# A vision tower: the CLS value in another bank, context 0 ahead of the CLS norm, late slots on VectorE

### Which function is being tuned?

```python
h = patchify(x, 16) @ W + b                     # (16, 64, 192), patch_dim 768
h = concatenate([cls_tok, h], axis=1)           # (16, 65, 192)
h = h + attention(layernorm(h))                 # 12 heads of 16, causal, scale 1/4
h = h + soft_moe(layernorm(h))                  # 8 experts x 4 slots
...
def soft_moe(X):
    Xn = l2_normalize(X, axis=-1)
    logits = einsum('bmd,dnp->bmnp', Xn, l2_normalize(slot_params, axis=1) * scale)
    D = softmax(logits, axis=1)                          # over the tokens
    C = softmax(logits.reshape(b, m, n * p), axis=2)     # over the 32 slots
    slots = einsum('bmd,bmnp->bnpd', Xn, D)
    H = gelu(einsum('bnpd,ndh->bnph', slots, W_down) + b_down)
    Y = einsum('bnph,nhd->bnpd', H, W_up) + b_up
    return einsum('bnpd,bmnp->bmd', Y, C)
```

### What was edited?

The CLS value's matmuls write `t_ps` in place of `w_ps`, so they no longer wait for the CLS key's copy out of `w_ps`; the wait moves to VectorE, which reads them. The turn of pair 2's first norm goes to `w_ps`. The CLS sum and the last operation of the CLS second norm go from VectorE to GpSimd, and the statistics and factor of that norm come later in VectorE's order, behind context 0. Embedding 1 is cut in four and two chunks, with the turn of norm 0 between them, in place of four filler matmuls; embedding 3 is cut in two and four chunks, the first two ahead of projection 0. At the end the turned dispatch weights and the slots of late pair 0 go from ScalarE to VectorE, three filler matmuls go, and the order of the last products changes: all CLS products come behind the slot outputs, three of them behind all token outputs.

```diff
--- before.py
+++ after.py
@@ -211,6 +211,7 @@
             return o_ps if p == PAIRS - 2 else q_ps
 
         in_next, in_a, in_b, in_c, in_d = (sem(n) for n in ("in_next", "in_a", "in_b", "in_c", "in_d"))
+        cls_v_done = sem("cls_v_done")
         in_first, in_wt = [sem("in_first_0"), sem("in_first_1")], [sem("in_wt_0"), sem("in_wt_1")]
         const_a, idle_ready, ones_ready, zeros_ready = (
             sem(n) for n in ("const_a", "idle_ready", "ones_ready", "zeros_ready"))
@@ -273,11 +274,13 @@
 
 
         PACKED = 2
-        WAIT_INPUTS, WAIT_COPY, WAIT_NORM2, WAIT_DISP = 15, 4, 14, 3
+        WAIT_INPUTS, WAIT_NORM2 = 15, 14
+
+        FIRST_CHUNKS, AHEAD_CHUNKS = 4, 2
         IDENT, POWERS, GROUP_MASK, CAUSAL, BLOCKS, EXPERT_MASK, CONSTANTS = 2, 5, 8, 12, 15, 18, 23
         LN1_STEPS, LN2_STEPS = 4, 6
 
-        names = ("stats mean var_eps rstd ln ln_turned ln_t key_ps key v_ps v v_biased v_turned v_t wo_ps attn h".split()
+        names = ("stats mean var_eps rstd ln ln_turned ln_t key_ps key v v_biased v_turned v_t wo_ps attn h".split()
                  + [f"norm2_{i}" for i in range(1, LN2_STEPS + 1)] + "xn xn_turned xn_t".split())
         CLS = {name: i + 1 for i, name in enumerate(names)}
         names = "logits max exp inv comb turned rows".split()
@@ -411,6 +414,15 @@
                     pool.wait_ge(cls_step, CLS["attn"])
                 pool.tensor_tensor(h_all[:, p, :], h_all[:, p, :], cls_attn[:, :], ALU.add).then_inc(hbo_ready, 1)
 
+            def cls_residual():
+                pool.wait_ge(cls_step, CLS["attn"])
+                pool.tensor_tensor(cls_h[:, :], cls_attn[:, :], cls_in, ALU.add).then_inc(cls_step, 1)
+
+            def cls_norm2():
+                pool.wait_ge(cls_step, CLS["h"] + LN2_STEPS)
+                pool.tensor_scalar(cls_xn[:, :], cls_h[:, :], c2_mv[:, 0:1], c2_s[:, 5:6], ALU.subtract, ALU.mult)\
+                    .then_inc(cls_step, 1)
+
             def norm2_powers(p):
                 power(ln2_s[p % 2][:, 2:4], ln2_s[p % 2][:, 0:2], powers[:, 1:3], ln2_step[p % 2], LN2_STEPS * (p // 2) + 3)
 
@@ -441,10 +453,12 @@
             power(slot_ss[:, :, :], slot_ss[:, :, :], halves[:, :, :], slot_step, 2)
             pack_weights()
             norm1_power(2)
+            cls_residual()
             residual(0)
             power(c2_s[:, 2:4], c2_s[:, 0:2], powers[:, 1:3], cls_step, CLS["norm2_3"])
             residual(1)
             residual(2)
+            cls_norm2()
             for t in range(1, PAIRS - 1):
                 norm2_powers(t - 1)
                 relative(t - 1)
@@ -497,8 +511,7 @@
                 last.then_inc(cls_step, 1)
 
             def cls_value():
-                pe.wait_ge(cls_step, CLS["key"])
-                two_chunks(w_ps[:, 0:D], lambda k: cls_ln_t[0:DC, k, :], lambda k: w_v[0:DC, k, :]).then_inc(cls_step, 1)
+                two_chunks(t_ps[:, 0:D], lambda k: cls_ln_t[0:DC, k, :], lambda k: w_v[0:DC, k, :]).then_inc(cls_v_done, 1)
 
             def cls_projection():
                 pe.wait_ge(in_c, 16)
@@ -544,21 +557,22 @@
                     if done is not None:
                         last.then_inc(done, 1)
 
-            def embedding(p, bank, first=False):
+            def embedding(p, bank, first=False, chunks=slice(0, PC)):
                 if not first:
                     pe.wait_ge(in_next, 16 * p)
                 if p == 2:
-                    pe.wait_ge(ln1t_ready, 1)
-                if p > 2:
+                    pe.wait_ge(cls_step, CLS["v"])
+                if p > 3:
                     pe.wait_ge(ln1t_ready, p)
                 x = xt_first if first else xt_next
-                for c in range(PC):
+                for c in range(chunks.start, chunks.stop):
                     for i, part in enumerate(PC_PARTS):
                         if first and c == part.start:
                             pe.wait_ge(in_wt[i], 16)
                             pe.wait_ge(in_first[i], 16)
                     last = mm(bank[:, 0:D], x[:, c, :], wt[:, c, :], start=c == 0, stop=c == PC - 1)
-                last.then_inc(tok_done, 1)
+                if chunks.stop == PC:
+                    last.then_inc(tok_done, 1)
 
             def turn_norm1(p, bank):
                 norm1_wait(pe, p)
@@ -734,7 +748,7 @@
                 packed_queries_and_keys(t + 1)
                 if t >= 2:
                     turn_weights(t - 2)
-                embedding(t + 2, t_ps)
+                embedding(t + 2, t_ps, chunks=slice(AHEAD_CHUNKS if t == 1 else 0, PC))
                 if t == 1:
                     cls_turned(cls_xn, "xn_turned")
                 turn_norm2(t - 1, o_ps)
@@ -805,9 +819,9 @@
             embedding(0, t_ps, True)
             pe.wait_ge(const_a, IDENT)
             turn_biases()
-            embedding(1, o_ps)
+            embedding(1, o_ps, chunks=slice(0, FIRST_CHUNKS))
             turn_norm1(0, t_ps)
-            keep_clock(WAIT_COPY, q_ps)
+            embedding(1, o_ps, chunks=slice(FIRST_CHUNKS, PC))
             pe.wait_ge(bias_rows, 1)
             cls_turned(cls_ln, "ln_turned")
             pe.wait_ge(in_b, 16)
@@ -829,7 +843,9 @@
             masks(1)
             scores(1)
             turn_context(0, o_ps)
-            turn_norm1(2, t_ps)
+            pe.wait_ge(cls_step, CLS["attn"])
+            turn_norm1(2, w_ps)
+            embedding(3, t_ps, chunks=slice(0, AHEAD_CHUNKS))
             projection(0, o_ps)
 
             for t in range(1, PAIRS - 2):
@@ -865,7 +881,6 @@
             turn_late_disp(1)
             slot_inputs(PAIRS - 3)
             turn_late_disp(0)
-            keep_clock(WAIT_DISP, q_ps)
             late_inputs(1)
             late_inputs(0)
             for p in range(4):
@@ -873,20 +888,17 @@
             pe.wait_ge(late_slots_ready[0], 1)
             pe.wait_ge(late_slots_ready[1], 1)
             hidden_units(range(EARLY_IMAGES, B))
-            turn_late_comb()
             for p in SUMMED:
                 tokens_ahead(p)
+            turn_late_comb()
             biases_ahead(2)
-            cls_outputs(0)
             slot_outputs(2)
             slot_outputs(3)
-            token_outputs(4)
-            token_outputs(5)
-            cls_outputs(1)
-            token_outputs(6)
-            token_outputs(7)
-            cls_outputs(2)
-            cls_outputs(3)
+            cls_outputs(0)
+            for p in range(4, PAIRS):
+                token_outputs(p)
+            for c in range(1, GROUPS):
+                cls_outputs(c)
 
         @block.vector
         def _(dve):
@@ -921,8 +933,9 @@
                    .then_inc(cls_step, 1)
 
             def cls_values():
-                dve.wait_ge(cls_step, CLS["v_ps"])
-                dve.tensor_copy(cls_v[:, :], w_ps[:, 0:D]).then_inc(cls_step, 1)
+                dve.wait_ge(cls_v_done, 1)
+                dve.wait_ge(cls_step, CLS["key"])
+                dve.tensor_copy(cls_v[:, :], t_ps[:, 0:D]).then_inc(cls_step, 1)
                 dve.wait_ge(in_d, 16)
                 dve.wait_ge(cls_step, CLS["v"])
                 dve.tensor_tensor(cls_vb[:, :], cls_v[:, :], b_v, ALU.add).then_inc(cls_step, 1)
@@ -947,17 +960,14 @@
             def cls_output():
                 dve.wait_ge(cls_step, CLS["wo_ps"])
                 dve.tensor_tensor(cls_attn[:, :], w_ps[:, 0:D], b_o, ALU.add).then_inc(cls_step, 1)
-                dve.wait_ge(cls_step, CLS["attn"])
-                dve.tensor_tensor(cls_h[:, :], cls_attn[:, :], cls_in, ALU.add).then_inc(cls_step, 1)
+
+            def cls_statistics2():
                 dve.wait_ge(cls_step, CLS["h"])
                 norm2_mean(c2_bn, c2_mv, cls_h[:, :], cls_step, CLS["h"])
                 norm2_variance(c2_mv, c2_s, cls_step, CLS["h"])
 
             def cls_norm2():
                 norm2_factor(c2_s, cls_step, CLS["h"])
-                dve.wait_ge(cls_step, CLS["h"] + LN2_STEPS)
-                dve.tensor_scalar(cls_xn[:, :], cls_h[:, :], c2_mv[:, 0:1], c2_s[:, 5:6], ALU.subtract, ALU.mult)\
-                   .then_inc(cls_step, 1)
 
             def cls_largest_logit():
                 dve.wait_ge(cc_step, CC["logits"])
@@ -1118,6 +1128,8 @@
 
             def slot(t):
                 largest_scores(t)
+                if t == 1:
+                    cls_norm2()
                 residual_and_mean(t - 1, o_ps)
                 subtract_largest(t, 0)
                 variance(t - 1)
@@ -1233,8 +1245,8 @@
             cls_output()
             norm1(2)
             normalise_context(0, o_ps)
+            cls_statistics2()
             spread_values(1)
-            cls_norm2()
             for t in range(1, PAIRS - 2):
                 slot(t)
 
@@ -1270,15 +1282,17 @@
             late_slot_weights(0)
             turned_late_disp(1)
             slot_biases(0)
+            turned_late_disp(0)
             slot_biases(1)
             late_slots(1)
+            late_slots(0)
             late_token_weights(0)
             late_token_weights(1)
```

(22 more changed lines are left out.)

### Where does the old version spend its time?

One profiled execution on the slowest core, in us unless ns is written; L12 is line 12 of the kernel. 1 busy time (PEld: TensorE's weight loads), 2 busy tenths in 40 slices (PEclk: granted clock), 3 DMA queues, 4 the chain that ended last, 5 costly groups with the idle time before them and its releaser, 6 DMA issues.

```text
span 101.6 us, 3308 instructions
## 1 busy us (share of the span) xinstructions
PE 94.8 (93%) x1240; PEld 81.3 (80%) x1240; DVE 76.4 (75%) x279; ACT 53.7 (53%) x171; POOL 35.0 (34%) x75
## 2 busy tenths in 40 slices
PE   5899989998899999999999999999989799799991
PEld 3498877996797889989889998989877489488750
DVE  5626617959988898897878889887998886787441
ACT  3202360750368348465935855594681759668630
POOL 5714389017323704442280345146122003900000
PEclk9999999999999999999999999999999999999999
DMA  2999810023005000400040040000000000000044
GB/s 57 340 343 279 273 44 6 0 37 127 0 0 141 20 0 3 155 10 0 15 147 0 3 134 27 0 0 6 0 0 6 3 0 6 0 3 0 0 171 149
DMA packets 2608, 6.37 MB, mean 63 GB/s; under 512 B 304, under 2 KB 1088, under 8 KB 2592
## 3 DMA queue, kind: packets, MB, share of 16 engines
q1 hardware_dynamic: 2272, 5.76, 17.8%
q10 hardware_dynamic: 320, 0.41, 1.1%
HBM read 5.36 MB, written 0.80 MB: 61 GB/s over the span
## 4 chain that ended last, share of the span: by engine, by line
PE 72%; DVE 8%; issue 7%; POOL 4%; DMA 4%; ACT 3%; POOLq 0%; DVEq 0%; ACTq 0%
PE t_ps L560 13%; PE k_ps L574 6%; PE k_ps L472 5%; PE s_ps L619 5%; PE s_ps L607 4%; PE o_ps L472 4%; PE q_ps L472 4%; DMA xt_first<-xt 4%; PE o_ps L632 3%; PE o_ps L467 3%; PE s_ps L593 2%; PE o_ps L560 2%; POOL ln_s L385 2%; DVE s_max L1012 2%; PE w_ps L472 2%
## 5 line engine op out<-in xcount | busy, mean ns | idle before, releaser
L385 POOL TENSOR_TENSOR ln_s<-ln_s,powers 128x2 f32<-128x2 f32 x8 | 5.7, 714 | 27.6 <-DVE ln_s L938 27.6
L560 PE MATMUL t_ps<-wt,xt_next 128*128 128x192 f32 x72 | 12.7, 326 | 0.0
L560 PEld LDWEIGHTS t_ps<-wt,xt_next 128*128 128x128 f32 x72 | 11.6, 190 | 0.0
L1347 ACT ACTIVATE probs<-s_sub 128x260 f32<-128x260 f32 (+1 forms) x17 | 8.5, 509 | 3.4 <-DVE s_sub L1018 3.2
L385 POOL TENSOR_TENSOR ln_rstd<-ln_rstd,powers 128x1 f32<-128x1 f32 x8 | 4.5, 560 | 14.2 <-DVE ln_rstd L1054 14.2
L1018 DVE TENSOR_TENSOR s_sub<-s_ps,s_max 128x260 f32<-128x260 f32 (+1 forms) x17 | 8.7, 530 | 0.1
L1012 DVE TENSOR_REDUCE s_max<-s_ps 128x12 f32<-128x780 f32 x8 | 7.7, 967 | 0.7 <-PE s_ps L607 0.7
L1360 ACT ACTIVATE probs_t<-s_ps 128x512 f32<-128x512 f32 (+2 forms) x14 | 6.9, 493 | 1.1 <-PE s_ps L619 1.0
L574 PE MATMUL k_ps<-pb,ln_t 96*64 96x96 f32 x128 | 7.0, 252 | 0.4 <-ACT k_heads L1337 0.4
L619 PE MATMUL s_ps<-ident,probs 128*128 128x128 f32 x48 | 6.9, 278 | 0.4 <-ACT probs L1347 0.4
L574 PEld LDWEIGHTS k_ps<-pb,ln_t 96*64 96x64 f32 x128 | 5.5, 136 | 1.9 <-issue 1.3
(11 more groups left out here) (275 smaller groups left out, 237.7 us busy)
## 6 DMA issues: line engine op xcount, KB each, us to landing
xt_next<-xt SPq DMA_DIRECT2D x7, 384.0 KB, 3.1
pc<-pack_c SPq DMA_DIRECT2D x1, 769.0 KB, 8.5
wt<-wtok SPq DMA_DIRECT2D x2, 288.0 KB, 4.2
pb<-pack_b SPq DMA_DIRECT2D x1, 432.0 KB, 7.6
xt_first<-xt ACTq DMA_DIRECT2D x2, 192.0 KB, 4.4
out_tok<-h_all SPq DMA_DIRECT2D x1, 384.0 KB, 4.0
out_tok<-h_all SPq DMA_DIRECT2D x2, 192.0 KB, 2.0
pa<-pack_a SPq DMA_DIRECT2D x1, 194.5 KB, 4.8
```

What stands on the lines that cost most here:

```text
L385: pool.tensor_tensor(dst, src, exponents, ALU.pow).then_inc(step, 1)
L560: last = mm(bank[:, 0:D], x[:, c, :], wt[:, c, :], start=c == 0, stop=c == PC - 1)
L1347: act.activation(probs[p % 2][:, r].rearrange("p r m j -> p (r m j)"), s_sub[:, r].rearrange("p r h j -> p (r h j)"), ACT.Exp, scale=SM_SC ...
```

### What were the times without the change?

| | |
|---|---|
| time, median of 3 | 103.45 us (103.34 to 105.11) |
| the profiled execution's own time | 103.47 us |
| its span | 101.6 us |
| TensorE (PE) busy | 94.8 us, 93% |
| VectorE (DVE) busy | 76.4 us, 75% |
| ScalarE (ACT) busy | 53.7 us, 53% |
| GpSimd (POOL) busy | 35.0 us, 34% |
| TensorE's share of the chain that ended last | 72% |
| granted TensorE clock | 1.0 of full |
| embedding 1 in that chain (12 matmuls, two for each of 6 chunks) | 8.32 us, 2.19 us long |
| filler before the CLS turn in that chain | 10.78 us, 0.44 us long |
| CLS sum on VectorE | 23.06 us, 0.36 us long |
| CLS second norm's last operation on VectorE | 26.55 us, 0.38 us long |
| Gelu on ScalarE at the end | 94.66 us, 0.45 us for two |

### What happened to the run time?

Faster: a run takes 1.1% less time than it did.

The changed kernel takes 102.6 us (median of five, 102.17 to 104.06), the kernel before 103.45 us. The ratio of their times is 0.9892, with a 95% interval of 0.9853 to 0.9931: about 1.1 us (0.0108 x 103.45) less, with 0.4 us of uncertainty to either side. It is taken from the fast executions alone, without the slow ones of 104.06 us and, before, 105.11 us. The profiled execution took 102.6 us with a span of 100.9 us.

What follows compares the result with a forecast made beforehand. TensorE was taken to bound the kernel, its middle slots untouched, with VectorE setting pair 0's second norm. From 103.45 us, 0.2 us came off at the start and 0.2 at the end: about 103.05 us, range 102.4 to 103.7.

Steps and rivals of the forecast that it cites:

- Three waits of TensorE fall away: At the start, TensorE loses waits of 0.36 us (CLS value), 0.43 us (context 0) and 0.25 us (its turned form).
- So of the 0.8 us, 0.2 remain.: At pair 0's second norm, VectorE's chain leaves 0.2 us of TensorE's 0.8 us lead by mid slot 1.
- VectorE's term: At the start, VectorE loses CLS operations of 0.36 and 0.38 us but waits some 0.7 us for the context's matmuls.
- about 1 us: TensorE's wait before the turn of pair 0's second norm, 0.15 us before, grows to about 1 us.
- the two waits for the context: At the start, TensorE's waits of 0.43 us for context 0 and 0.25 us for its turned form fall away.
- the queries come about 0.2 us later: At the start, cut embedding 1 delays the queries about 0.2 us: two chunks run where 0.44 us of filler stood.
- Net 0.2 us: At the end, hidden units come 0.6 us earlier, a 0.32 us weight-load wait goes, a CLS product costs about 0.4 us.
- within 2%: Whole kernel: time within 2% of before, chance 0.93; faster by over 2% 0.04, slower 0.03.

Runs made afterwards that it cites:

- start part alone: Kernel before plus CLS value's bank, context 0 ahead of the CLS norm, two CLS operations on GpSimd, both embeddings in parts: ratio 0.9904, 102.43 us.
- end part alone: Kernel before plus late pair 0 on VectorE, end filler gone, last products and token sums in the new order: ratio 0.9920, 102.64 us.

### Why the direction was right and the size was not

**Main cause.** The change shortened TensorE's way at both ends.

At the start 0.82 us come off between the first queries and the turn (the transposition on TensorE) of pair 0's second norm, and they divide without a rest. 0.63 us come from the CLS value's matmuls, which no longer wait for the copy of the CLS key (from the queries to pair 0's values 4.02 us before, 3.39 with this move alone; with this move alone taken back out of the change 3.91, and 3.28 in the change). 0.11 us come from the cut of embedding 1, behind which the first eight matmuls of the queries take 0.88 us and not 1.00; the change with embedding 1 whole needs 18.81 us up to the turn, not 18.70. The last 0.08 us are VectorE's, between the CLS output and the turn (8.29 us before, 8.21 after). That the 0.63 us last up to the turn needs the relief of VectorE: with the CLS value's move alone only 0.38 us of them did.

At the end 0.57 us come off between the turn of the last second norm and the CLS output's sum, and they hang on the order of the last products: with the old order put back, and the Gelu's table still loaded early, the stretch takes 11.61 us, instead of 11.00 with the change and 11.57 before.

The kernel with the start part alone took 0.9904 of the time before, the one with the end part alone 0.9920, the whole 0.9892. With the CLS value's move alone the kernel took 103.07 us, with it taken back out of the change 102.89.

**The forecast of 103.05 us, 0.4 us less, had the direction and less than half of the size.** The change took about 1.1 us off, and the time of 102.6 us lay low in the range of 102.4 to 103.7. Three terms of its sum were mis-sized: the wait ahead of the CLS value at 0.36 us, the cut of embedding 1 at a cost of 0.2 us, and the new order of the last products, of which it counted a net 0.2 us.

**Wrong: "Three waits of TensorE fall away: 0.36 us ahead of the CLS value, ...".** The wait was sized by its idle time alone, and it was worth 0.63 us. The rest, 0.27 us, lies in the group behind it: the same four matmuls add 0.92 us to the chain of waits when they follow a wait and 0.65 us when they follow other matmuls. Behind the wait their first weight load starts together with their first matmul, at 14.54 us; with the value's move alone it starts 0.10 us ahead of it (14.56 and 14.66), while the group before is still in work until 14.83. The Trainium skill, page "Perfetto Trace Analysis", section "Tensor Engine Instruction (MATMUL, LD_WEIGHTS)", says that the end of a TensorE instruction in a profile is estimated and not observed. The trace agrees as far as it can show it: counted by starts alone, the value's group comes 0.53 us sooner after the turn in front of it (0.76 us before, 0.23 with the value's move alone) and the next group 0.10 us sooner after that (0.85 and 0.75 us), together 0.63 us.

**Wrong: "So of the 0.8 us, 0.2 remain."** The forecast does not say of what the 0.2 us are made; its own terms give them as 0.36 us for the CLS value, less 0.2 for the later queries, plus 0.04 for VectorE (0.36 + 0.38 - 0.7). Measured, these three are 0.63, 0.11 gained in place of 0.2 lost, and 0.08 us. VectorE's term was read rightly, but for a pause of 0.21 us at 30.08 us, before the change, where it waits for GpSimd. The two operations given to GpSimd are nearly used up by a pause that ends with the context's matmuls, at 23.39 us: from the end of the CLS output at 22.28 us to the next operation at 23.41 VectorE did 0.38 us of work and lost 0.75 (0.16 us of waiting for GpSimd, 0.26 by which the norm of pair 2 took longer, 0.33 of waiting for TensorE). What was mis-sized is all on TensorE, ahead of the CLS output, and VectorE moves with it: the CLS output came 7.21 us after pair 0's values began, before and after alike (22.67 - 15.46 and 21.92 - 14.71).

That TensorE's wait at the turn became 1.03 us, where "about 1 us" was forecast, is luck. TensorE was ready for the turn at 30.81 us before (30.96 - 0.15) and at 29.10 after (30.13 - 1.03), so it was ahead by 1.7 us and not by 0.8, and it kept 0.8 us of that and not 0.2. That the two waits for the context (0.43 and 0.25 us) would not reach the time, but turn into this wait, fits: in the 0.82 us there is no part left for them. They were not taken back alone.

The relief of VectorE is needed all the same. The CLS value's move alone kept only 0.38 of its 0.63 us up to the turn, and the rest of the start part without it brings 0.20 us (19.32 against 19.52 us), but the two together bring 0.82 us.

**Wrong for this pair of profiles: "the queries come about 0.2 us later".** They came at 11.44 us before and at 11.43 after. The forecast has four of six chunks end 0.65 us before the norm. By the trace of the kernel before the whole embedding ended at 10.50 us, 0.19 after the norm's last operation (9.93 + 0.38 us); four chunks, 0.65 us less, end 0.46 us before it. So the cut also saves the 0.19 us by which TensorE was late for the turn. How much it costs or saves hangs on when the inputs arrive. In two profiles with early inputs it cost 0.24 us, as forecast (queries at 11.28 us with the end part alone, where the embedding is whole, and at 11.52 with the start part alone, where it is cut, the norm ending at 10.14 and 10.17). With late inputs it saved: from the start of embedding 1 to the queries it took 2.78 to 2.98 us where the whole embedding takes 3.10. In the time neither shows: the ratio is 0.9894 with the embedding whole and 0.9892 with it cut, to 0.004.

**Wrong: the end's "Net 0.2 us".** It was said that an earlier table hands over the hidden units 0.6 us earlier, that a weight load then no longer waits 0.32 us for them, and that the CLS product moved behind them costs 0.4 us. The first is right: counted from the last turn, the table's load starts 1.10 us earlier and the spread hidden units are done 0.70 us earlier (7.69 us before, 6.99 after). The second is not: with the old order and early hidden units the load has the same 0.32 us of idle time, and the stretch takes 11.61 us. The third is not either: moving 0.43 us of work from before the hidden units to behind them costs nothing in itself, because the sum stays. It brings the slot outputs 0.49 us nearer to the last turn (7.80 us before, 7.31 after), and this uses the early table: the load of their weights starts at 93.97 us, and the hidden units are done at 93.98. Hidden units as late as before (7.69 us from the last turn) would have let this load start 0.7 us later, which is an estimate from these rows; the new order with the late table was not run. So the early table alone is worth nothing, and it is argued, not shown, that the new order needs it.

What the forecast put at nothing is that the same products take less time in the new order. The chain of waits before, from the slot outputs on:

```profile
95.63 0.85 PE o_ps L771 x4
...
97.13 0.36 PE t_ps L792
97.49 0.16 PE t_ps L792
97.65 0.43 PE s_ps L799 x2
98.08 0.36 PE s_ps L792
98.45 0.15 PE s_ps L792
98.61 0.77 PE s_ps L799 x4
```

and after:

```profile
94.30 0.65 PE o_ps L785 x4
...
95.60 0.43 PE s_ps L813 x2
96.03 0.36 PE t_ps L806
96.39 0.16 PE t_ps L806
96.55 0.16 PE s_ps L806
96.71 0.15 PE s_ps L806
96.88 1.09 PE s_ps L813 x6
```

The first slot outputs take 0.65 us where they took 0.85 behind a CLS product, the four token outputs 0.83 us in one row where they took 1.03 in two, and the four CLS products 1.52 us where they took 1.63: 0.51 us for the same work. The filler's 0.33 us bring 0.12 more, since the matmuls of late pair 0 behind it then wait 0.21 us for their turned weights, and 0.05 us are lost where the turn of the combining weights moved. This makes the 0.57 us.

**Right.** The middle slots did not move (56.87 and 56.86 us), neither end got slower, and the change stayed within 2%. The clock stayed at its full level (1.0 granted) with seven filler matmuls fewer.

**Lost behind the engines.** The engines finish 1.4 us earlier in the profiles, and the span of the profiled execution is only 0.7 us shorter. There the last token store's issue took 1.30 us instead of 0.33, and the end came 2.53 us after the CLS store's issue instead of 1.82. The kernel with embedding 1 whole again has the same end, with its stores as near together, and in its profile that issue took 0.38 us. Its engines finished 1.35 us earlier than before (98.05 against 99.40 for the CLS output's sum) and its span was 1.3 us shorter (100.3 us against 101.6), so with a short issue nothing was lost. How often the issue is slow, and how much of the gap between 1.4 us and the measured 1.1 us it explains, stays open, since one execution of each kernel was traced.

### What carries over to other kernels?

Size a wait of TensorE not by the idle time in front of a group but by what the chain takes up to the next group, with the wait and without it; here 0.36 us of idle time was worth 0.63 us. Before a saving is written off because another engine sets the next meeting point, look whether that engine's chain starts downstream of the same saving. Where TensorE works off a list without a pause, an earlier input alone is worth nothing; what helps is a list whose products follow each other more cheaply, and here that was products of one kind in one row. And idle time in front of a weight load is not proof that the operand came late: look when the operand was ready.

### What did the runs show of the hardware that was not expected?

**VectorE beside GpSimd.** The norm of pair 2 on VectorE takes 0.38 us before and 0.64 us in every kernel in which GpSimd adds the CLS sum at that moment. The timeline of the kernel after:

```profile
22.37 0.60 POOL L419 TENSOR_TENSOR cls_h<-cls_attn,pa 128x192 f32<-128x192 f32 x1
22.44 0.64 DVE L1069 TENSOR_SCALAR ln<-h_all,ln_mv,ln_rstd 128x192 f32<-128x192 f32 x1 [0.16 <-POOL ln_rstd L388]
```

The Trainium skill, page "SBUF — State Buffer", section "Who interferes with whom", says that a VectorE `tensor_scalar` in a two-port mode and a GpSimd instruction exclude each other for a whole instruction. The trace agrees that the VectorE operation is hindered, but not plainly with the whole: an operation of 0.38 us that began only at GpSimd's end (22.97) would end at 23.35 us, and it ended at 23.08. A GpSimd row's length is rough, and no row shows the mode of the operation. The 0.26 us cost nothing here, because VectorE then waited 0.33 us for the context.

**The issue of a store.** The last token store's issue took 0.33 us in all four profiles in which it began about 0.9 us after the one before, and 1.30, 1.34, 1.48 and 0.38 us in the four in which it began 0.44 or 0.45 us after. Where it was slow, 2.43 to 2.55 us passed from the CLS store's issue to the end, otherwise 1.81 to 1.97 us. The spacing goes with it, but is not enough to bring it about; stores spaced otherwise were not tried.
